# Pair products of a half-head in four GpSimd instructions instead of two, with a new order on every engine

**Trace summary.** The page is one execution under the profiler, slowest core; times in us unless marked ns, Lnnn a source line. Parts: engine busy times, 40 slices in busy tenths (PEclk is TensorE's granted clock), DMA queues, the critical chain, the costliest instruction groups (busy, mean ns, idle before and its releaser), DMA issues. The chain is left out here.

```text
span 133.0 us, 2442 instructions; the slowest of 8 cores (129.2 to 133.0 us)
## 1 busy us (share of the span) xinstructions
PE 117.2 (88%) x802; PEld 95.7 (72%) x802; DVE 115.3 (87%) x217; ACT 80.3 (60%) x202; POOL 79.2 (60%) x130
## 2 busy tenths in 40 slices
PE   6965989879999996999887999999999999999730
PEld 6964657557767773768575779888888888888520
DVE  0049999999999999999999999998979988699562
ACT  4063794830362253017878998988765899787850
POOL 5038887968996578886987367335322523454460
PEclk9999599999999999999999999999999999999985
DMA  3998998400000000000000000000000000000044
GB/s 67 162 270 178 416 308 230 140 0 0 2 2 0 2 0 5 0 0 0 0 0 0 5 0 0 0 2 5 0 0 0 7 0 0 5 0 0 0 156 159
DMA packets 3755, 7.06 MB, mean 53 GB/s; under 512 B 672, under 2 KB 1952, under 8 KB 3616
## 3 DMA queue, kind: packets, MB, share of 16 engines
q1 hardware_dynamic: 3744, 6.92, 18.8%
HBM read 5.87 MB, written 1.05 MB: 52 GB/s over the span
## 5 line engine op out<-in xcount | busy, mean ns | idle before, releaser
L465 PE MATMUL conv_b<-pair,t_in 128*128 128x288 f32 x96 | 27.1, 427 | 2.7 <-DVE z L969 2.7
L497 PE MATMUL gate_up<-xn_cols,w_gu 128*128 128x256 f16 x192 | 27.4, 273 | 0.7 <-ACT gate_up L622 0.6
L465 PEld LDWEIGHTS conv_b<-pair,t_in 128*128 128x128 f32 x96 | 18.5, 201 | 8.8 <-DVE z L969 4.1
L497 PE MATMUL conv_b<-xn_cols,w_gu 128*128 128x256 f16 x160 | 22.7, 273 | 0.0
L806 POOL TENSOR_TENSOR h<-silu_g,h 128x256 f16<-128x256 f32 x22 | 15.0, 686 | 10.7 <-ACT h L629 9.5
L497 PEld LDWEIGHTS gate_up<-xn_cols,w_gu 128*128 128x128 fp8e5 x192 | 18.4, 98 | 4.1 <-ACT gate_up L622 1.5
L465 PE MATMUL conv_a<-pair,t_in 128*128 128x288 f32 x64 | 17.9, 417 | 0.6 <-DVE pair L1037 0.6
L798 POOL CAST h<-silu_g 128x256 f16<-128x256 f32 x16 | 6.7, 416 | 17.6 <-DVE silu_g L1023 17.4
L497 PEld LDWEIGHTS conv_b<-xn_cols,w_gu 128*128 128x128 fp8e5 x160 | 15.5, 98 | 2.1 <-issue 0.2
L622 ACT ACTIVATE gate_up<-gate_up,step_scale 128x256 f32<-128x256 f32 x38 | 15.2, 456 | 2.0 <-PE gate_up L497 1.9
L465 PEld LDWEIGHTS conv_a<-pair,t_in 128*128 128x128 f32 x64 | 11.4, 190 | 4.3 <-issue 1.0
(11 more groups left out here) (138 smaller groups left out, 231.5 us busy)
## 6 DMA issues: line engine op xcount, KB each, us to landing
c_cols<-ctx SPq DMA_DIRECT2D x3, 384.0 KB, 9.7
packed_gu<-gu_packed SPq DMA_DIRECT2D x1, 1152.0 KB, 11.9
x_in<-x SPq DMA_DIRECT2D x4, 256.0 KB, 8.8
t_in<-taps SPq DMA_DIRECT2D x4, 256.0 KB, 9.3
out<-x_in SPq DMA_DIRECT2D x8, 128.0 KB, 2.2
packed_dn<-dn_packed SPq DMA_DIRECT2D x1, 704.0 KB, 14.0
c_cols<-ctx SPq DMA_DIRECT2D x2, 192.0 KB, 6.5
packed_gu<-gu_packed SPq DMA_DIRECT2D x1, 256.0 KB, 9.3
```

The lines of the kernel that those rows point to most:

```text
L465: mm = pe.matmul(conv_home(n)[:, half, 0:PAIRS], t_in[:, head, (n - b) * P:(n - b + 1) * P], pair32[:, head % PAIR_HOMES, 2 * b + half, :] ...
L497: mm = pe.matmul(bank[:, up * COLS:up * COLS + COLS], w, xn_cols[:, part, k, rows], start=(k == 0 and up == 0 and part == 0), stop=(up == ...
```

**Old kernel.**

| what | before |
|---|---|
| time, median of 2 runs | 134.49 us (134.35 to 134.62) |
| profiled execution: time, span of its slowest core | 134.71 us, 133.0 us |
| busy PE / DVE / ACT / POOL | 117.2 / 115.3 / 80.3 / 79.2 us |
| GpSimd products of pairs, 128x768 | 6 at 1996 ns |
| GpSimd products of pairs, 128x128 | 6 at 498 ns |

**Task.**

```python
# block 1: gated attention-like layer; 8 channels of ctx make one head, one ssm_kernel row per head
kv  = einsum('bhil,bhjl->bijhl', k, v)            # k = v = ctx: all 8 x 8 channel products
y   = irfft(rfft(kv, 2 * L) * rfft(ssm_kernel, 2 * L))[..., :L]   # causal convolution along L = 512
out = einsum('bijhl,bhil->bjhl', y + kv * D, layernorm(x))
x   = x + tanh(g_xattn) * out
# block 2: gated feed-forward with 4-bit weights, inner size 1408
gate, up = split(layernorm(x) @ dequant(gate_up).T)
y   = (silu(gate) * up) @ dequant(down).T
x   = x + tanh(g_ffn) * y / rms(y)
```

**Patch.** On GpSimd the 128x768 product becomes three of 128x256, each over one channel distance; the 128x128 one stays. Half-heads (3, 0) and (3, 1) move from GpSimd to VectorE, so VectorE has four of the eight and GpSimd four. All positions in the order are new, the assignment of rescales, down rescales, roundings and sums is new, and the first four accumulators use two banks instead of four.

```diff
-POOL_SUMS = {(0, 1), (0, 3), (1, 0), (1, 3), (2, 1), (2, 2), (2, 3), (3, 0), (3, 1), (3, 3)}
-DVE_PAIRS = {(0, 1), (2, 1)}
+POOL_SUMS = {(0, 0), (0, 3), (1, 0), (1, 1), (1, 3), (2, 1), (2, 2), (3, 0), (3, 1), (3, 3)}
+DVE_PAIRS = {(0, 1), (2, 1), (3, 0), (3, 1)}
-DVE_RESCALES = {...}    # 34 of 66, 14 of them in the first pass
+DVE_RESCALES = {...}    # 27 of 66, 8 of them in the first pass
-ACT_DOWN = {...}        # 18 of 40, 8 of them in the first pass
+ACT_DOWN = {...}        # 15 of 40, 4 of them in the first pass
-POOL_HIGH = {...}       # 16 of 22
+POOL_HIGH = {...}       # 14 of 22
...
-    "stats": [1, 18, 33, 55],
-    "scalars": [2, 25, 45, 84],
-    "make_q": [4, 27, 52, 90],
-    "pairs": [[5, 22], [28, 19], [50, 43], [87, 75]],
-    "step_ratios": 11,
+    "stats": [1, 23, 41, 73],
+    "pairs": [[3, 9], [18, 24], [54, 46], [102, 67]],
+    "scalars": [7, 44, 51, 82],
+    "make_q": [13, 48, 59, 86],
+    "step_ratios": 15,
+    "weight_peaks": 21,
-    "weigh": [[20, 26, 36, 49], [56, 65, 74, 82], [92, 103, 113, 123], [129, 136, 151, 172]],
+    "weigh": [[22, 30, 42, 50], [62, 72, 78, 88], [94, 99, 113, 129], [145, 159, 170, 191]],
-    "weight_peaks": 127,
...
-PAIR_BANKS = [0, 1, 2, 3, 0, 1, 2, 3, 0, 1, 2, 3, 0, 1, 2, 3, 0, 1, 2, 3, 0, 1]
+PAIR_BANKS = [0, 1, 0, 1, 2, 3, 0, 1, 2, 3, 0, 1, 2, 3, 0, 1, 2, 3, 0, 1, 2, 3]
...
-                    pe.wait_ge(pairs_ready[head][b // 2], 2)
+                    pe.wait_ge(pairs_ready[head][b // 2], 2 if (head, b // 2) in DVE_PAIRS else 4)
...
-                pool.tensor_tensor(products[:, :, HALF:4 * HALF].rearrange("p g (d c) -> p g d c", d=3),
-                                   spread(columns[:, g, 0:HALF], 0, 3), spread(columns[:, g, 8:8 + HALF], 8, 3),
-                                   ALU.mult).then_inc(pairs_ready[head][n], 1)
+                for d in range(1, 4):
+                    pool.tensor_tensor(products[:, :, d * HALF:d * HALF + HALF], columns[:, g, 0:HALF],
+                                       columns[:, g, 8 * d:8 * d + HALF], ALU.mult).then_inc(pairs_ready[head][n], 1)
```

More of the change, by code:

```diff
@@ L48 @@
 PE_SUMS = set()
-POOL_SUMS = {(0, 1), (0, 3), (1, 0), (1, 3), (2, 1), (2, 2), (2, 3), (3, 0), (3, 1), (3, 3)}
-DVE_PAIRS = {(0, 1), (2, 1)}
+POOL_SUMS = {(0, 0), (0, 3), (1, 0), (1, 1), (1, 3), (2, 1), (2, 2), (3, 0), (3, 1), (3, 3)}
+DVE_PAIRS = {(0, 1), (2, 1), (3, 0), (3, 1)}
 ACT_STATS = {1, 2, 3}
 ACT_NORMS = {0, 1, 2}
-DVE_RESCALES = {(0, 0, 0), (0, 1, 2), (0, 3, 0), (0, 3, 2), (0, 4, 0), (0, 5, 2), (0, 6, 0), (0, 6, 1), (0, 7, 0), (0,
[3 rows of a table removed]
-ACT_DOWN = {(0, 0, 0), (0, 0, 1), (0, 0, 2), (0, 0, 7), (0, 1, 0), (0, 1, 1), (0, 1, 3), (0, 1, 5), (1, 0, 1), (1, 0,
-    2), (1, 0, 4), (1, 0, 5), (1, 0, 7), (1, 1, 3), (1, 1, 4), (1, 1, 7), (1, 1, 8), (1, 1, 9)}
@@ L59 @@
-POOL_HIGH = {(0, 2), (0, 3), (0, 4), (0, 5), (0, 6), (0, 8), (0, 9), (0, 10), (1, 0), (1, 3), (1, 5), (1, 6), (1, 7),
-    (1, 8), (1, 9), (1, 10)}
+DVE_RESCALES = {(0, 4, 1), (0, 5, 0), (0, 6, 2), (0, 7, 0), (0, 7, 2), (0, 8, 1), (0, 9, 0), (0, 9, 1), (1, 0, 1), (1,
+    2, 0), (1, 2, 1), (1, 2, 2), (1, 3, 0), (1, 3, 2), (1, 4, 0), (1, 4, 2), (1, 5, 0), (1, 6, 1), (1, 6, 2), (1, 7,
+    0), (1, 8, 0), (1, 8, 1), (1, 8, 2), (1, 9, 0), (1, 9, 1), (1, 9, 2), (1, 10, 2)}
+ACT_DOWN = {(0, 0, 3), (0, 0, 6), (0, 1, 1), (0, 1, 2), (1, 0, 0), (1, 0, 3), (1, 0, 4), (1, 0, 5), (1, 0, 6), (1, 0,
+    8), (1, 1, 0), (1, 1, 3), (1, 1, 6), (1, 1, 7), (1, 1, 9)}
@@ L62 @@
+POOL_HIGH = {(0, 2), (0, 3), (0, 4), (0, 5), (0, 6), (0, 7), (0, 9), (1, 1), (1, 2), (1, 4), (1, 5), (1, 6), (1, 7),
+    (1, 9)}
 PLACES = {
     "zero": 0,
-    "stats": [1, 18, 33, 55],
-    "scalars": [2, 25, 45, 84],
-    "squares": [[3, 14], [15, 17], [39, 31], [51, 48]],
-    "make_q": [4, 27, 52, 90],
-    "pairs": [[5, 22], [28, 19], [50, 43], [87, 75]],
[L69 to L73, removed]
@@ L74 @@
-    "step_ratios": 11,
[L75 to L78, removed]
-    "weigh": [[20, 26, 36, 49], [56, 65, 74, 82], [92, 103, 113, 123], [129, 136, 151, 172]],
-    "sum": {(0, 0): 30, (0, 1): 35, (0, 2): 60, (0, 3): 58, (1, 0): 66, (1, 1): 78, (1, 2): 88, (1, 3): 95, (2,
-        0): 99, (2, 1): 106, (2, 2): 120, (2, 3): 131, (3, 0): 141, (3, 1): 168, (3, 2): 161, (3, 3): 182},
@@ L82 @@
[L82 to L92, removed]
@@ L93 @@
-    "weight_peaks": 127,
[L94 to L98, removed]
[4 rows of a table removed]
-    "rescale": [[[158, 166, 173], [156, 171, 181], [179, 190, 199], [185, 196, 211], [202, 213, 225], [209, 221,
[3 rows of a table removed]
[L107 to L124, removed]
+    "stats": [1, 23, 41, 73],
+    "squares": [[2, 8], [14, 16], [40, 38], [66, 70]],
+    "pairs": [[3, 9], [18, 24], [54, 46], [102, 67]],
+    "tanh": 4,
+    "silu_table": 5,
+    "add_skip": [6, 34, 61, 76],
@@ new lines @@
+    "scalars": [7, 44, 51, 82],
+    "conv": [[[10], [12, 19], [27, 29, 32], [35, 39, 43, 45]], [[49], [58, 60], [69, 71, 74], [77, 79, 81, 83]],
+        [[87], [93, 96], [98, 101, 108], [112, 116, 120, 124]], [[127], [134, 140], [152, 156, 162], [166, 173,
+        179, 184]]],
+    "gate_factors": 11,
+    "make_q": [13, 48, 59, 86],
+    "step_ratios": 15,
+    "turn_q": [17, 53, 65, 90],
+    "take_q": [20, 57, 68, 92],
+    "weight_peaks": 21,
+    "weigh": [[22, 30, 42, 50], [62, 72, 78, 88], [94, 99, 113, 129], [145, 159, 170, 191]],
@@ new lines @@
+    "peaks_turn": 25,
+    "widen_peaks": 26,
+    "sum": {(0, 0): 28, (0, 1): 36, (0, 2): 56, (0, 3): 63, (1, 0): 75, (1, 1): 85, (1, 2): 84, (1, 3): 95, (2,
+        0): 117, (2, 1): 109, (2, 2): 121, (2, 3): 136, (3, 0): 151, (3, 1): 168, (3, 2): 180, (3, 3): 201},
+    "peaks_back": 31,
+    "take_peaks": 33,
+    "peak_factors": 37,
+    "step_last": 47,
+    "turn_block": [[52, 55, 64, 89], [104, 105, 106, 107], [130, 131, 133, 144], [192, 194, 195, 223]],
+    "down_bits": [80, 299, 311],
@@ new lines @@
+    "down_values": [91, 308, 319],
+    "add_attention": [97, 110, 153, 232],
+    "square2": [100, 114, 157, 253],
+    "norm_scalars": [103, 119, 164, 261],
+    "normalise": [111, 122, 169, 267],
+    "turn_x": [115, 126, 177, 273],
+    "x_high": [118, 128, 182, 283],
+    "x_low": [123, 132, 187, 294],
+    "gate_bits": [125, 141, 155, 174, 200, 226],
+    "gate_values": [135, 150, 167, 190, 214, 274],
+    "gate_up": [[[137, 143, 149, 158], [138, 146, 160, 171], [176, 183, 197, 209], [188, 199, 207, 218], [204,
[4 rows of a table added]
@@ new lines @@
+    "rescale": [[[139, 147, 154], [142, 148, 163], [178, 186, 198], [196, 203, 210], [206, 217, 229], [211, 220,
[3 rows of a table added]
+    "silu": [[161, 175, 215, 225, 242, 250, 275, 292, 298, 322, 338], [346, 358, 381, 395, 423, 426, 441, 452,
+        472, 487, 494]],
+    "make_h": [[165, 185, 222, 236, 251, 260, 279, 297, 306, 331, 344], [352, 372, 387, 399, 428, 436, 447, 458,
+        477, 492, 500]],
+    "h_high": [[172, 189, 227, 240, 255, 266, 284, 301, 329, 337, 349], [357, 375, 391, 402, 432, 440, 451, 461,
+        482, 495, 504]],
@@ new lines @@
+    "h_low": [[181, 193, 230, 243, 257, 269, 286, 304, 333, 340, 353], [361, 378, 393, 406, 435, 443, 454, 465,
+        486, 498, 507]],
+    "down": [[[202, 213, 235, 249, 312, 323, 345, 360, 370, 420, 501], [224, 248, 262, 285, 317, 330, 343, 422,
+        478, 491, 503]], [[382, 392, 401, 430, 442, 459, 470, 481, 493, 505, 515], [364, 384, 400, 413, 448,
+        462, 473, 485, 497, 509, 516]]],
+    "scale_down": [[[208, 219, 244, 258, 315, 327, 351, 365, 374, 424], [238, 254, 278, 290, 324, 335, 347, 431,
+        484, 496]], [[385, 396, 407, 434, 446, 463, 474, 488, 499, 510], [367, 389, 403, 416, 455, 468, 479,
+        490, 502, 512]]],
@@ L125 @@
+    "take_y": [[506, 508], [517, 519]],
     "turn_y": [511, 513, 522, 523],
-    "square_y": [515, 520, 525, 527],
-    "y_scalars": [518, 524, 528, 530],
-    "finish": [521, 526, 529, 531],
+    "square_y": [514, 520, 525, 527],
+    "y_scalars": [518, 524, 528, 529],
+    "finish": [521, 526, 530, 531],
 }
```

**Effect.** The kernel now needs 2.3% less time.

| what | before | after |
|---|---|---|
| time, median | 134.08 us (10 runs) | 131.26 us (11 runs) |
| ratio, 95% interval | | 0.9771 (0.9727 to 0.9816) |
| profiled execution: time, span of its slowest core | 134.71, 133.0 us | 130.71, 129.0 us |
| TensorE busy from 40 to 80 us, mean of the eight cores | 36.76 us | 39.34 us |
| last weighing of the attention ends, mean of the eight cores | 62.8 us | 65.5 us |

The kernel is 2.3% faster by the ratio, with an interval from 1.8 to 2.7%, and 2.8 us by the medians. The means in the table are worked out from the traces' answers for each of the eight cores.

What follows compares the result with a forecast made beforehand. VectorE was taken to set the pace until about 80 us, TensorE after. VectorE 2.8 - 1.2 + 1 = 2.6 us earlier, most of it usable by TensorE, gave 132.0 us, range 129.8 to 134.6 us.

Steps and rivals of the forecast that it cites:

- What bounds the kernel: Until about 80 us VectorE sets the pace, then TensorE; gain can only come from TensorE's idle time before 80 us.
- How the idle time would be filled: Before 80 us VectorE gets 2.6 us earlier, most of which TensorE can use in its idle time.
- The shares: VectorE loses 6 first-pass rescales (4.1 us), gains two half-heads (2.5 us) and 4 down rescales (2.8 us): 1.2 us more.
- The split: GpSimd product in thirds holds VectorE's SBUF instructions less: about four cases, 5.6 us, of which 2.8 us comes back.
- The start: At the first head VectorE fills its wait for q with the first pair product, 1 us earlier.
- The strongest way to be slower: q up to 2.5 us later, VectorE held as before, denser ScalarE delaying TensorE: 137.3 us; chance of over 2% slower 0.07.

**Why the time came out near the forecast, and where the reasoning was wrong.**

The forecast was 132.0 us, 2.5 us less than before; the change brought 2.8 us (131.26 us, ratio 0.9771). Several steps behind it don't hold, so the closeness is in part luck.

- *What bounds the kernel.* It held that VectorE sets the pace up to 80 us and TensorE behind, and that a gain can only come out of TensorE's idle time before 80 us. That is right: from 80 to 120 us both kernels keep TensorE busy (39.95 us of 40 before, 39.57 after, means of the cores), and from 40 to 80 us its busy time rose from 36.76 to 39.34 us, while the mean span of a core fell from 130.5 to 128.2 us.
- *How the idle time would be filled.* This step failed. The forecast had VectorE 2.6 us ahead, and TensorE following. VectorE isn't ahead: the attention's last weighing (the VectorE multiplication of a convolved block by q) ends at 65.5 us in the mean, before at 62.8, and VectorE is busy 39.6 us of 40 from 40 to 80 us, before 39.4. **The main cause is that the new order, together with the new shares, lets TensorE do 2.6 us more work between 40 and 80 us**. In the traces it is feed-forward matmuls that fill the waits while the attention still runs: the first one starts at 50.6 us in place of 56.8, in two PSUM banks that the convolution doesn't need, and ScalarE, busy 12.4 us in place of 5.0 from 40 to 60 us in the slowest cores, does their rescales. The busy time of 39.34 us stays with the split undone (39.42) and with the old start (39.36), and falls to 36.88 us, the value of the kernel before, when only the old shares are put back; that kernel took 140.06 us, a ratio of 1.0338. With eight of the early steps moved behind the last convolution it is 34.28 us and the kernel took 137.78 us beside 130.34. Both lost more time than the change had brought, so they show that the gain needs the two together, not what each is worth.
- *What the forecast didn't look at.* Of TensorE's 3.2 us of waits from 40 to 80 us the longest, 1.3 us, was for sums on GpSimd, not for VectorE. In that stretch GpSimd spent 3.5 us on scale factors of the weights, with a sum queued behind them, and VectorE some 2.2 us. The new order does this work before 24 us, and that wait is gone. How much of the gain is this and how much the early matmuls no run separates.
- *The shares.* The forecast counted them as 1.2 us of extra VectorE work before 80 us (6 rescales less, two half-heads and 4 down rescales more), a loss. Most of the 6 don't fall there: from 40 to 80 us VectorE does 7 rescales in place of 8, and 3 down rescales in place of none (slowest cores). The count also missed what matters: whose queue an early rescale stands in. With the old shares TensorE waited 2.8 us for VectorE's rescales and 3.0 us for its silu products between 60 and 120 us; ScalarE, busy 5 of 20 us from 40 to 60 us before, had room for them.
- *The split.* Right in kind: a VectorE instruction that works on SBUF can be held until a GpSimd instruction ends. A 66-column product took 1.83 us beside the whole GpSimd product and 0.75 us beside its pieces. The Trainium skill, "SBUF — State Buffer", in "SBUF: two separate sides", says that the port pair which the two engines share is locked for a whole instruction and that the loser is blocked; the traces agree. Not every instruction is held: VectorE's own sum took its usual 1.47 us beside a GpSimd sum of 1.04 us. Alone in the kernel before, the split took VectorE's busy time in the first 40 us from 33.3 to 31.2 us, 2.1 of the 2.8 us of the forecast. In the changed kernel it gives VectorE no time in sum: with the split undone the small pair product still takes 346 ns and the q rows 0.55 us (1904 ns and 2.02 us before), since the new order hardly runs them beside a GpSimd pair product, and VectorE's first 40 us hold 31.1 us of work against 31.3 to 32.1. The forecast counted a hold that the order had by itself mostly removed. The undoing still cost 1.4 us by the medians (131.76 against 130.34 us), 2.0 us by the ratios (0.9856 against 0.9707, intervals that overlap a little); by which way is not shown.
- *The start.* The microsecond from doing pair products ahead of q isn't there. The new start put alone into the kernel before took 134.13 to 137.88 us beside 134.45 to 137.30. q's rows now begin at 10.0 to 11.8 us, where seven of the eight cores of the kernel before had them at 6.2 to 6.9 us: what VectorE gains by filling its wait, TensorE loses. With q first again, the changed kernel was about 1.2 us slower in its median core, because the work then ran into a gap behind, from 20 to 40 us; one whole execution stands behind that, so it is weak.
- *The strongest way to be slower* was q behind the first products, splits that don't help and a crowded ScalarE, 137.3 us. q did come later, and the splits gave VectorE nothing, but ScalarE hardly held TensorE up: one wait of 0.4 us is left from 40 to 80 us, and from 80 to 120 us TensorE is still busy 39.57 of 40 us.

So the time was met by wrong terms that made up for each other: 2.8 us for the split, whose undoing cost 1.4 to 2.0 us and no VectorE time, 1 us for a lead that isn't there, and nothing for the filling of TensorE, though with the split undone 1.9 to 2.7 us were left of the 3.9 to 4.1 us that the changed kernel gained beside it.

**What to carry to other kernels.**

When one engine is full and another waits for it, look for work of a later stage that needs the waiting engine and a third, idle one, and that has its own buffers; a shorter chain on the full engine isn't the only gain. Look also for small work that sits in the full stretch and could run earlier, where the engines have room, as the scale factors do here. An order and its shares belong together: one taken without the other can be slower than neither (1.0338 here), so judge an assignment by the queue it joins, not by its sum. Where VectorE and GpSimd both work on SBUF, a GpSimd instruction can hold a VectorE one for its whole length. Cutting it into three cost GpSimd 10 to 20% and gave VectorE 2.1 us in the old order; running the two apart, as the new order does, gives about as much without a cut (30.9 us of work in VectorE's first 40 us with the new start alone, 33.3 before). So when a change both moves and cuts, test the cut alone in both orders.

**What the runs showed of the hardware.**

- The hold goes both ways. GpSimd's one-column power for q's scalar took 1.27 us beside VectorE's 128x768 pair product, and 0.57 us in the kernel before without one. The same page of the Trainium skill says that whichever of the two starts first gets the pair; here VectorE had started 0.35 us earlier, in agreement.
- A gain at the front can be lost at a load. The split alone made the typical core 2 us faster and the slowest no faster. In the profiled execution's slowest core ScalarE reached an instruction of the last head 3.90 us before its data, and the q rows of the head ahead stood behind it in its queue.
